# The row of maxima of an attention kernel is laid out nine steps behind the search instead of eight

### What is the reference?

```python
Q = rope(layernorm(x) @ Wq); K = rope(ctx @ Wk); V = ctx @ Wv        # 16, 4, 4 heads of 64
scores = einsum('hqd,hkd->hqk', Q, K) / 8 + rel_pos_bias[:, clip(|q - k|, 0, 383)]
x = x + (softmax(where(mask, scores, -1e9)) @ V) @ Wo
x = x + tanh(layernorm(x) @ weight @ aux_weight1 @ aux_weight2 + bias)
```

### What does the change do?

ROW_STEP grows by one, and with it ROW_PLACE (from piece 8 to piece 9 of the next unit's search); ScalarE's copy, which was one step behind the layout, stays at the step it had, and so falls into the same step as the layout.

```diff
-ROW_STEP = TILES + 8
+ROW_STEP = TILES + 9
 ...
 ROW_PLACE = [min(steps[ROW_STEP - TILES]) for steps in SEEK_AT]
 ...
             def take_row(h, u, j):
-                if j == ROW_STEP + 1:
+                if j == ROW_STEP:
                     act.wait_ge(s_row, unit(h, u) + 1)
                     act.activation(q_low[D:P, u, :], a_ps[D:P, ROW_PLACE[1 - u] % A_BUFS, :], ACT.Copy).then_inc(s_max, 1)
```

### Where does the old version spend its time?

One profiled execution on the slowest core, in us unless ns is written; L12 is line 12 of the kernel. 1 busy time (PEld: TensorE's weight loads), 2 busy tenths in 40 slices (PEclk: granted clock), 3 DMA queues, 4 the chain that ended last, 5 costly groups with the idle time before them and its releaser, 6 DMA issues. The chain is left out here.

```text
span 1874.2 us, 48230 instructions
## 1 busy us (share of the span) xinstructions
PE 1789.5 (95%) x18614; PEld 1135.7 (61%) x18614; DVE 1741.7 (93%) x2765; ACT 1624.2 (87%) x3219; POOL 475.9 (25%) x422
## 2 busy tenths in 40 slices
PE   4896999999999999999999999999999999999997
PEld 1352566666666666666666666666666666666667
DVE  6865899999999999999999999999999999999995
ACT  2746899999999999999999999999999999999963
POOL 3751222222121323222221213222222212132220
PEclk9998999999999999999999999999999999999999
DMA  6556000000002100000103000000113000000100
GB/s 251 197 174 209 23 6 27 7 27 8 33 20 82 38 6 28 6 27 7 35 28 105 7 7 23 6 28 6 41 34 94 8 27 8 7 23 6 35 2 12
DMA packets 49078, 80.48 MB, mean 43 GB/s; under 512 B 6448, under 2 KB 28080, under 8 KB 48848
## 3 DMA queue, kind: packets, MB, share of 16 engines
q1 hardware_dynamic: 48848, 77.39, 12.4%
HBM read 58.84 MB, written 18.53 MB: 41 GB/s over the span
## 5 line engine op out<-in xcount | busy, mean ns | idle before, releaser
L1127 ACT ACTIVATE prob<-s_ps 128x512 f32<-128x512 f32 x1632 | 988.0, 623 | 116.1 <-DVE s_ps L1247 104.9
L1258 DVE TENSOR_TENSOR prob_lo<-prob 128x1024 bf16<-128x1024 f32 (+1 forms) x816 | 867.4, 1066 | 31.6 <-ACT prob L1127 27.7
L1074 PE MATMUL o_ps<-values,prob 128*128 128x129 f16 x6528 | 787.5, 221 | 4.7 <-DVE prob_lo L1258 1.7
L1112 ACT ACTIVATE seen<-a_ps 128x512 bf16<-128x512 f32 (+1 forms) x1264 | 769.5, 616 | 12.1 <-PE a_ps L1033 9.8
L1076 PE MATMUL o_ps<-values,prob_lo 128*128 128x65 f16 x6528 | 744.1, 193 | 0.0
L1074 PEld LDWEIGHTS o_ps<-values,prob 128*128 128x128 bf16 x6528 | 604.5, 98 | 209.6 <-issue 9.2
L1076 PEld LDWEIGHTS o_ps<-values,prob_lo 128*128 128x128 bf16 x6528 | 588.0, 98 | 187.1
L1307 POOL TENSOR_TENSOR prob_lo<-prob 128x512 bf16<-128x512 f32 x272 | 338.3, 1244 | 1276.6 <-DVE prob_lo L1258 1276.6
L1033 PE MATMUL a_ps<-k_seek,q_seek 128*128 128x512 f16 (+1 forms) x1664 | 614.0, 375 | 15.2 <-PEq L327 8.4
L1055 PE MATMUL s_ps<-q_hihi,k_hilo 128*128 128x512 f16 x1632 | 618.8, 379 | 3.2 <-ACT prob L1127 3.2
L1056 PE MATMUL s_ps<-q_low,k_high 128*128 128x512 f16 x1632 | 618.8, 379 | 0.0
(11 more groups left out here) (124 smaller groups left out, 617.0 us busy)
## 6 DMA issues: line engine op xcount, KB each, us to landing
table<-bias_scr SPq DMA_DIRECT2D x16, 896.0 KB, 4.3
v_scr<-vst SPq DMA_DIRECT2D x13, 516.0 KB, 3.9
values<-v_scr SPq DMA_DIRECT2D x24, 258.0 KB, 2.8
k_scr<-parts SPq DMA_DIRECT2D x12, 512.0 KB, 3.7
k_hilo<-k_scr SPq DMA_DIRECT2D x48, 128.0 KB, 2.8
q_scr<-parts SPq DMA_DIRECT2D x8, 512.0 KB, 3.4
q_hihi<-q_scr SPq DMA_DIRECT2D x64, 64.0 KB, 2.2
ctxT<-in_ctxT SPq DMA_DIRECT2D x13, 256.0 KB, 5.9
```

Source lines behind the costliest of these rows:

```text
L1074: pe.matmul(acc, prob_hi[:, buf(h, s), rows, 1], values[:, t, :], start=(place == 0 and r % 2 == 0), stop=False, skip_group_check=True)
L1112: act.activation(to, a_ps[:, bank(u, i), 0:w], ACT.Copy).then_inc(s_copy, 1)
L1127: act.activation(prob[:, buf(h, s), :], s_ps[:, s % S_BUFS, :], ACT.Exp, scale=1.0 / SCALE).then_inc(s_exp, 1)
L1258: dve.tensor_tensor(prob_lo[:, bufs, :], prob[:, bufs, :], prob_hi[:, bufs, :, 1], ALU.subtract).then_inc(s_lo, 1)
```

### How long did it take before?

| what | value |
|---|---|
| median of 3 runs | 1876.32 us (1875.86 to 1877.99) |
| profiled execution | 1876.1 us |
| its span | 1874.2 us, granted TensorE clock 0.99 |
| TensorE matmuls (PE) busy | 1789.5 us, 95% |
| VectorE (DVE) busy | 1741.7 us, 93% |
| ScalarE (ACT) busy | 1624.2 us, 87% |
| GpSimd (POOL) busy | 475.9 us, 25% |
| layouts of a row (L1042) | 32, of 4 matmuls each |
| copies of a row (L1118) | 32, 592 ns each |

### Faster or slower?

New time over old: 1.0013, so close to no change.

| | before | with the change |
|---|---|---|
| median of 22 runs | 1875.88 us (1873.94 to 1877.99) | 1877.98 us (1876.61 to 1880.71) |
| ratio | | 1.0013, 95% interval 1.0007 to 1.0019 |
| span of the profiled execution | 1874.2 us | 1876.6 us |

The account below looks back on a forecast made before the run. TensorE, its matmuls busy 95% of the span, was taken to bound the kernel; with its sum 0, ScalarE's loss given back and VectorE's work untouched, 1876.5 us was forecast, range 1871 to 1881 us.

Parts of the forecast that it names:

- The stall at unit 1's row stays, at another line: At the layouts of unit 1's row, TensorE's idle 0.65 us, 15 times, 9.8 us in all, moves to piece 8.
- TensorE's sum is 0: In TensorE's order, the row's four small matmuls (0.22 us) are done a step later, with a sum of 0.
- ScalarE loses a little, and the near steps give that back: ScalarE's copy waits for the row, some 0.25 us later at unit 0's row; near steps without copies give it back.
- The way to the other side: ScalarE's delay of up to 0.25 us reaches TensorE at all 32 rows: 8 us more, 1884 us; chance of slower 0.20.

### Why was the prediction right, and where a term of it was off?

**The main cause of the measured 2.1 us** is ScalarE's wait inside its own step, ahead of work that was ready. With the layout and the copy in one step, ScalarE stands idle 0.41 us for unit 0's row, and what follows comes 0.16 us later than before: its exponentials, VectorE's low parts, VectorE's addition of the biases, the exponential that needs it, and ScalarE's copy of the sums. TensorE's first products of the next head wait for that copy, and their gap grew from 0.15 to 0.31 us. So half a head, taken from one copy of the sums to the next, grew from 51.16 to 51.33 us where it holds unit 0's row: 15 x 0.17 = 2.5 us. The half with unit 1's row became 0.08 us shorter, which gives 1.1 us back and leaves 1.4 us. With ScalarE's early copy alone, the row still eight steps behind, the half head grew in the same way (51.16 to 51.31 us). With the change kept but the row laid ahead of the products, so that ScalarE hardly waits, it was 51.12 us, and the kernel took 1875.42 us instead of 1877.98 us. With the change kept but ScalarE's exponential put ahead of its copy of the row, it was 51.12 us and 1874.97 us.

The time lay within the range, but the range had room for more than twice the loss. The term that made the loss had been put at nothing, and the 1.1 us that came back had not been forecast, so the good fit of the number is in part luck.

**"The stall at unit 1's row stays, at another line": right.** Forecast was that piece 8 of the search takes the bank that the row had and so waits for the same reading of near piece 5. Of 0.65 us at the layout before, 0.56 us stand ahead of piece 8 now, and the row itself waits no more. Here the wait for the bank did not go away, as another tenant took the bank at the same place in TensorE's order.

**"TensorE's sum is 0": nearly.** The half with unit 1's row shrank from 51.94 to 51.86 us. The piece of the search starts 0.05 us after VectorE's reading has ended (964.94 to 964.99), where the row had started 0.15 us after it (963.50 to 963.65). What in the start of the row takes the 0.1 us was not tried.

**"ScalarE loses a little, and the near steps give that back": the size was right, the giving back only at one of the two rows.** The delay forecast for unit 0's row was 0.25 us, and 0.16 us came. At unit 1's row nothing was lost. The search that follows has near steps (whose piece VectorE reads itself, so that ScalarE has no copy to make) at 9 and 13, and VectorE does not wait for ScalarE there. At the next copy of the sums ScalarE stands idle 0.18 us for TensorE's products, before the change and after it, so it had made its delay good; that the near steps did this was not tried by itself. At unit 0's row the next near step is step 15, six steps off. VectorE has no backlog there: before the change it already waited 0.84 us for ScalarE, two steps after ScalarE's copy. So the delay passed to VectorE before ScalarE could make it good, and VectorE, which then works almost without a pause up to its addition of the biases, kept it. The prediction looked at the buffers of scores between ScalarE and TensorE, which do hold three steps. It left out VectorE, which stands between the two, and the copy of the sums, for which TensorE has no second buffer to go on with.

**The way to the other side**, that ScalarE's delay of 0.25 us reaches TensorE at all 32 rows and costs 8 us, had the right mechanism at half of the rows with 0.17 us, and less than a third of the price. The Trainium skill, page "PSUM — Partial Sum Buffer", section "Engine vs sequencer instructions", states that ScalarE's queue is strictly first in, first out. The traces agree: in the changed kernel the exponential whose scores were done at 810.54 stood behind the waiting copy until 811.77, and with the order turned round it went 0.09 us ahead of the layout.

**What stays open.** The loop accounts for 1.4 us of the 2.1 us (interval about 1.3 to 3.6 us), so the other 0.7 us are not clear of the noise. But the start of the work points to them. VectorE's first near reading waits for the table of biases to land. Meanwhile TensorE gets ten pieces into the first search with the row at eight steps, but only eight with the row at nine, as piece 8 then needs the bank of near piece 5. From that first reading to the first piece of the second search it took 19.22 us before and 18.78 us with the early copy alone, but 20.38 to 20.43 us in the changed kernel and its two variants. Up to the first copy of the sums it was 84.00 us with the early copy alone and 85.20 to 85.26 us with the row at nine steps. The profile of the kernel before hides this, with 85.27 us. From about 189 to 196 us its granted TensorE clock was at the lower of its two levels (0.50 in the rows from 190 to 194 us, 1.2 GHz), after TensorE had been busy 3.1 of 5 us; it rose again after 6.0 busy us of 6.9. Pieces of the search took 0.61 to 0.63 us there, and 0.38 to 0.39 us in the changed kernel, which had a clock of 1.00 in the same stretch. The medians fit a loss at the start: against the kernel before, the changed kernel and its two variants are 0.7 to 1.1 us slower than their halves account for, and the early copy alone is 0.3 us faster. No run changed the start alone, and all five profiles have a few us at the lower clock soon after that reading, so this part is not shown.

### What carries over to other kernels?

When a producer and its consumer are put into one step, ask what else stands behind the consumer in its queue: an engine that waits 0.4 us in order delays work that was ready, even where its busy share is 86%. Slack counted between two engines is worth only as much as the slack of the engine between them. If a result must be used in the step in which it is made, lay it out early in the producer's step or place independent work ahead of it in the consumer's; here each took the 0.17 us away. And check what a profile names as the end of a gap against the waits that the program has: here it named VectorE's low parts where the wait was for ScalarE's copy.

### What did the runs show that was not expected?

- The loop is regular to a degree that makes 0.1 us measurable: 14 or 15 halves of one kind agree within 0.02 us, while the times of whole runs spread over 4 us. For changes of a tenth of a per cent the halves told what the times alone could not.
- One short gap holds the whole difference in the half with unit 0's row. That half differs by up to 0.21 us between the five kernels, but without TensorE's gap ahead of the first products of a head (0.11 to 0.31 us) it is 51.02 us in all of them.
- A profile with a stretch at the lower clock can hide a loss. From the first near reading to the first copy of the sums the two profiles differ by 0.03 us (85.27 us before, 85.24 us with the change), though the kernel before had been ahead at the second search (19.22 against 20.42 us).
